# A small vision tower on one core: attention of the first feed-forward block on differences to key 0

### What does this kernel compute?

```python
sx = einsum('bsh,ndh->bnsd', x, hl_w) + hl_b[None, :, None, :]
pad = sx == 0
q = einsum('bnsd,neod->bneso', sx, wq)
k = einsum('bnsd,nod->bnso', sx, wk)
v = einsum('bnsd,nod->bnso', sx, wv)
causal = where(tril(ones((s, s), bool)), 0.0, -inf)
att = softmax(einsum('bnesd,bntd->bnest', q, k) * d ** 0.5 + causal, axis=-1)
qkv = where(pad[:, :, None], 0.0, einsum('bnest,bntd->bnesd', att, v))
out = transpose(qkv, (0, 1, 3, 2, 4)).reshape(b, nh, s, ne * d)
gs = softmax(einsum('bnsf,nef->bnse', out, gate_w) + gate_b[None, :, None, :], axis=-1)
mixed = einsum('bnsed,bnse->bnsd', out.reshape(b, nh, s, ne, d), gs)
resid = sx[arange(nh), arange(nh)]
hn = layernorm(mixed + resid, ln_g, ln_b)
```

### What was edited?

A softmax over keys doesn't change when the score of key 0 is taken from each score, and its weights add up to one. The new kernel forms the differences k(t) - k(0), v(t) - v(0) and gate(t) - gate(0), sets the score of key 0 to zero, and takes scores, gate sums and mixture over the 10 pairs with t from 1 to s. The terms of key 0 are added once: GpSimd adds the gate's terms to the gate bias, and one more matrix product adds v(0) in PSUM. Token 0 needs no scores: its weight is set to 1 at the start. VectorE now forms the score products of tokens 1, 2 and 3, and GpSimd those of token 4 alone (before: 0, 1, 2 and 3, 4). GpSimd takes the gate's differences and the base terms behind them and ahead of `iszero`, whose sum on ScalarE (ACT) stands ahead of the second group's exponential. The number of products of zeros behind the padding test falls from 42 to 26, and 6 stand in place of 10 ahead of it. The sums over experts of the mixture's weights take 2 reductions in place of 5.

```diff
-WARM_GATES = 42
+WARM_GATES = 26
...
+        sxv = kvg[:, :, 0:VW]
+        gt = kvg[:, :, VW:FW]
...
         def gate_products(engine, s):
-            n = (s + 1) * NE
-            return engine.tensor_tensor(gprod[s][:, 0:n, :].rearrange("b k (f h) -> b k f h", h=NH),
-                                        gt[:, 0:s + 1, :].rearrange("b t (e f h) -> b (t e) f h", e=NE, h=NH),
-                                        over(fp[:, s, 0:s + 1, :].rearrange("b t (e h) -> b (t e) h", h=NH), NE, 2),
+            return engine.tensor_tensor(gprod[s][:, 0:s * NE, :].rearrange("b k (f h) -> b k f h", h=NH),
+                                        dgt[:, 1:s + 1, :].rearrange("b t (e f h) -> b (t e) f h", e=NE, h=NH),
+                                        over(fp[:, s, 1:s + 1, :].rearrange("b t (e h) -> b (t e) h", h=NH), NE, 2),
                                         ALU.mult)
         def mixed_products(engine, t):
             return engine.tensor_tensor(mixp[:, t, t:S, :].rearrange("b s (n d) -> b s n d", n=NH),
-                                        over(sxv[:, t, D:2 * D].rearrange("b (n d) -> b n d", n=NH), S - t, 1),
+                                        over(dkv[:, t, D:2 * D].rearrange("b (n d) -> b n d", n=NH), S - t, 1),
                                         over(pc[:, t:S, t, :], DH, 3), ALU.mult)
+        def score_products(engine, s, q):
+            return engine.tensor_tensor(fprod[s][:, :, :].rearrange("b t (e c) -> b t e c", e=NE),
+                                        over(q.rearrange("b (e c) -> b e c", e=NE), s, 1),
+                                        over(dkv[:, 1:s + 1, 0:D], NE, 2), ALU.mult)
...
+            pool.wait_ge(dkv_ready, 3)
+            pool.wait_ge(fq_ready, 1)
+            score_products(G, S - 1, fq_last[:, :]).then_inc(fprod_ready, 1)
+            pool.wait_ge(kv_first, 1)
+            pool.wait_ge(kvg_ready, 3)
+            G.tensor_tensor(dgt[:, 1:S, :], gt[:, 1:S, :], over(gt[:, 0, :], S - 1, 1), ALU.subtract).then_inc(dgt_ready, 1)
+            G.tensor_tensor(gt_half[:, :], gt[:, 0, 0:2 * NC], gt[:, 0, 2 * NC:4 * NC], ALU.add).then_inc(pool_step, 1)
+            pool.wait_ge(pool_step, 1)
+            G.tensor_tensor(gt_first[:, :], gt_half[:, 0:NC], gt_half[:, NC:2 * NC], ALU.add).then_inc(pool_step, 1)
+            pool.wait_ge(pool_step, 2)
             pool.wait_ge(rows_in, 16)
...
+            for base in [gprod[s][:, s * NE, :] for s in range(1, S)] + [lg[:, 0, :]]:
+                last = G.tensor_tensor(base, gt_first[:, :], part(rows_sb, ROWS, "gate_b"), ALU.add)
+            last.then_inc(base_ready, 1)
             G.tensor_scalar(iszero[:, :, :], sxv[:, :, 0:D], 0.0, None, ALU.is_equal).then_inc(iszero_ready, 1)
-            pool.wait_ge(g_ready, 1)
             pool.wait_ge(fp_ready, 1)
-            gate_products(G, 4).then_inc(gprod_ready, 1)
+            gate_products(G, S - 1).then_inc(gprod_ready, 1)
             pool.wait_ge(pc_ready, 1)
-            for t in (2, 3, 4):
+            for t in (3, 4):
...
             pe.wait_ge(aT_lo, 2)
...
+            mm(bank[3][:, 0:FW], aT[:, 0, :], wf[:, 0:FW]).then_inc(kv_mm, 1)
+            mm(bank[6][:, 0:FW], aT[:, 1, :], wf[:, 0:FW]).then_inc(kv_mm, 1)
+            pe.wait_ge(prep_cp, 8)
+            w_q = wf[:, FW:FW + NE * D]
+            mm(bank[0][:, 0:NE * D], aT[:, 1, :], w_q).then_inc(fq_mm, 1)
+            mm(bank[4][:, 0:FW], aT[:, 2, :], wf[:, 0:FW])
+            pe.wait_ge(aT_hi, 2)
+            mm(bank[4][:, FW:2 * FW], aT[:, 3, :], wf[:, 0:FW]).then_inc(kv_mm, 1)
+            mm(bank[5][:, 0:FW], aT[:, 4, :], wf[:, 0:FW]).then_inc(kv_mm, 1)
+            mm(bank[7][:, 0:NE * D], aT[:, 4, :], w_q).then_inc(fq_mm, 1)
+            mm(bank[2][:, 0:NE * D], aT[:, 2, :], w_q).then_inc(fq_mm, 1)
+            mm(bank[1][:, 0:NE * D], aT[:, 3, :], w_q).then_inc(fq_mm, 1)
+            pe.wait_ge(fq_ready, 1)
             for s in range(S):
                 last = mm(bank[7][0:NH, s * D:(s + 1) * D], aT[:, s, 0:NH], wf[:, FW + NE * D:])
             last.then_inc(sxc_mm, 1)
-            pe.wait_ge(g_ready, 1)
+            pe.wait_ge(kvg_ready, 3)
             keep_warm(1, spare=5)
             pe.wait_ge(sxc_ready, 1)
             pe.wait_ge(onehot_in, 16)
...
                 last = mm(y_ps[:, :, n * DH:(n + 1) * DH], onehot_sb[:, n, :], sxc[:, :, n * DH:(n + 1) * DH],
                           start=(n == 0), stop=False, skip_group_check=True)
             last.then_inc(resid_mm, 1)
-            keep_warm(10)
+            keep_warm(4)
+            pe.wait_ge(resid_ready, 1)
+            mm(y_ps, aT[:, 0, :], over(wf[:, D:2 * D], S, 1), start=False, stop=False, skip_group_check=True)
+            keep_warm(2)
             pe.wait_ge(pads_ready, 1)
             mm(bank[4][0:1, 0:1], pads[:, :], ones_col[:, :]).then_inc(pads_mm, 1)
             keep_warm(WARM_GATES)
-            pe.wait_ge(resid_ready, 1)
-            for t, ready, n in ((0, mixp_dve, 1), (2, mixp_pool, 1), (1, mixp_dve, 2), (3, mixp_pool, 2), (4, mixp_pool, 3)):
+            for t, ready, n in ((1, mixp_dve, 1), (3, mixp_pool, 1), (2, mixp_dve, 2), (4, mixp_pool, 2)):
...
-            act.wait_ge(sxv_mm, 2)
...
+            act.wait_ge(dkv_ready, 1)
+            A.copy(kvg[:, 1, :], bank[6][:, 0:FW]).then_inc(kvg_ready, 1)
+            act.wait_ge(fq_mm, 2)
+            A.copy(fq_last[:, :], bank[7][:, 0:NE * D]).then_inc(fq_ready, 1)
+            act.wait_ge(dkv_ready, 2)
+            A.copy(kvg[:, 2:4, :], bank[4][:, 0:2 * FW].rearrange("b (s c) -> b s c", c=FW)).then_inc(kvg_ready, 1)
+            act.wait_ge(dkv_ready, 3)
+            A.copy(kvg[:, 4, :], bank[5][:, 0:FW]).then_inc(kvg_ready, 1)
             act.wait_ge(sxc_mm, 1)
             A.copy(sxc[:, :, :], bank[7][0:NH, 0:S * D].rearrange("b (s d) -> b s d", s=S)).then_inc(sxc_ready, 1)
             act.wait_ge(resid_mm, 1)
             A.copy(resid[:, :, :], bank[5][:, 0:S * D].rearrange("b (s d) -> b s d", s=S)).then_inc(resid_ready, 1)
-            exponent(2, fp[:, LO, 0:S0, :], fs[:, LO, 0:S0, :], scale=float(DH) ** 0.5)
+            exponent(2, fp[:, 1:3, 0:3, :], fs[:, 1:3, 0:3, :], scale=float(DH) ** 0.5)
             act.wait_ge(iszero_ready, 1)
             A.activation(iszero[:, :, :], iszero[:, :, :], ACT.Copy, accum_out=pads[:, :]).then_inc(pads_ready, 1)
             exponent(3, fp[:, HI, :, :], fs[:, HI, :, :], scale=float(DH) ** 0.5)
...
+            link(V.memset(fs[:, :, :, :], -1e30))
+            V.memset(fs[:, :, 0, :], 0.0)
+            V.memset(fp[:, 0, 0, :], 1.0)
...
-            dve.wait_ge(sxv_mm, 1)
-            V.tensor_copy(sxv[:, 0:2, :], bank[3][:, 0:2 * FW].rearrange("b (s c) -> b s c", c=FW)[:, :, 0:VW]
-                          ).then_inc(sxv_dve, 1)
...
+            def difference(tokens, src):
+                n = tokens.stop - tokens.start
+                return V.tensor_tensor(dkv[:, tokens, :], src, over(kvg[:, 0, 0:2 * D], n, 1), SUB)
+            dve.wait_ge(kv_mm, 1)
+            V.tensor_copy(kvg[:, 0, :], bank[3][:, 0:FW]).then_inc(kv_first, 1)
+            dve.wait_ge(kv_first, 1)
+            dve.wait_ge(kv_mm, 2)
+            difference(slice(1, 2), bank[6][:, 0:2 * D].unsqueeze(1)).then_inc(dkv_ready, 1)
+            dve.wait_ge(fq_mm, 1)
+            dve.wait_ge(dkv_ready, 1)
+            n_prod = {1: step(score_products(V, 1, bank[0][:, 0:NE * D]))}
+            dve.wait_ge(kv_mm, 3)
+            difference(slice(2, 4), bank[4][:, 0:2 * FW].rearrange("b (s c) -> b s c", c=FW)[:, :, 0:2 * D]
+                       ).then_inc(dkv_ready, 1)
+            dve.wait_ge(kv_mm, 4)
+            difference(slice(4, 5), bank[5][:, 0:2 * D].unsqueeze(1)).then_inc(dkv_ready, 1)
             def score_sums(s):
-                return V.tensor_reduce(fs[:, s, 0:s + 1, :].rearrange("b t c -> b (t c)"),
+                return V.tensor_reduce(fs[:, s, 1:s + 1, :].rearrange("b t c -> b (t c)"),
                                        fprod[s][:, :, :].rearrange("b t (c d) -> b (t c) d", d=DH), X, ADD)
-            blocks = ((LO, S0), (HI, S))
+            blocks = ((slice(1, 3), 3), (slice(3, 5), 5))
             def by_key(t, g):
                 return t[:, blocks[g][0], 0:blocks[g][1], :].rearrange("b s t c -> b s c t")
...
             def gate_sums(s):
                 return V.tensor_reduce(lg[:, s, :], gprod[s][:, :, :].rearrange("b k c -> b c k"), X, ADD)
-            for s in range(S0):
-                done(n_prod[s])
-                last = score_sums(s)
-            link(last)
+            done(n_prod[1])
+            score_sums(1)
+            for i, (s, bk) in enumerate(((2, 2), (3, 1))):
+                dve.wait_ge(fq_mm, 3 + i)
+                dve.wait_ge(dkv_ready, 2)
+                n_prod[s] = step(score_products(V, s, bank[bk][:, 0:NE * D]))
+            done(n_prod[2])
+            link(score_sums(2))
             n_max = step(key_max(0))
+            done(n_prod[3])
+            n_s3 = step(score_sums(3))
```

(72 more changed lines are left out.)

### Where does the old version spend its time?

One profiled execution on the slowest core, in us unless ns is written; L12 is line 12 of the kernel. 1 busy time (PEld: TensorE's weight loads), 2 busy tenths in 40 slices (PEclk: granted clock), 3 DMA queues, 4 the chain that ended last, 5 costly groups with the idle time before them and its releaser, 6 DMA issues.

```text
span 103.0 us, 1369 instructions
## 1 busy us (share of the span) xinstructions
PE 89.8 (87%) x479; PEld 60.2 (58%) x479; DVE 59.8 (58%) x185; ACT 29.8 (29%) x96; POOL 24.2 (24%) x34
## 2 busy tenths in 40 slices
PE   6979999999999999959996989899993879999800
PEld 2579799785396696334445447746453545888600
DVE  5100000468938329999886386677898971019991
ACT  4000011598113143130010340405600085815500
POOL 3000000072640029912006000140923400004400
PEclk9999999995569999999999999999999999999998
DMA  2999994000000000000000000000000000000002
GB/s 70 288 365 374 263 302 146 2 0 0 0 0 0 0 0 10 0 3 0 0 0 0 0 0 0 6 3 0 0 0 0 0 0 0 0 0 0 6 0 64
DMA packets 2637, 4.89 MB, mean 48 GB/s; under 512 B 472, under 2 KB 1472, under 8 KB 2630
## 3 DMA queue, kind: packets, MB, share of 16 engines
q1 hardware_dynamic: 2598, 4.80, 14.8%
q0 software_dynamic: 32, 0.00, 0.0%
HBM read 4.64 MB, written 0.16 MB: 47 GB/s over the span
## 4 chain that ended last, share of the span: by engine, by line
PE 52%; DVE 34%; ACT 4%; DMA 3%; issue 3%; SPq 1%; DVEq 0%; ACTq 0%
PE psum L425 49%; DVE ysum L1279 5%; DVE fs L1006 4%; DMA x_sb<-in_x 3%; PE psum L438 3%; DVE lg L1035 2%; DVE fprod L1001 2%; DVE yprod L1275 1%; DVE pvp L972 1%; DVE gprod L308 1%; ACT aT L710 1%; DVE prod L939 1%; DVE pc L1136 1%; DVE att L974 1%; DVE sc L943 1%
## 5 line engine op out<-in xcount | busy, mean ns | idle before, releaser
L425 PE MATMUL psum<-idle 128*128 128x512 bf16 x136 | 35.9, 404 | 1.0 <-DVE idle L890 1.0
L425 PEld LDWEIGHTS psum<-idle 128*128 128x128 bf16 x136 | 13.1, 102 | 15.5 <-issue 2.1
L425 PE MATMUL psum<-wt_sb,x_sb 128*128 128x128 f32 (+2 forms) x74 | 12.3, 329 | 0.7 <-DMA x_sb<-in_x 0.7
L425 PEld LDWEIGHTS psum<-wt_sb,x_sb 128*128 128x128 f32 x74 | 11.4, 232 | 2.1 <-DMA x_sb<-in_x 1.0
L906 DVE BATCH_NORM_STATS2 st<-h 128x6 f32<-128x64 f32 x16 | 2.4, 215 | 16.3 <-ACT h L765 16.1
L425 PE MATMUL psum<-wd_sb,gT 128*128 128x264 f32 (+3 forms) x44 | 9.3, 368 | 0.0
L360 POOL TENSOR_TENSOR prod<-q_sb,h 128x320 f32<-128x320 f32 x4 | 3.3, 854 | 23.1 <-ACT q_sb L730 23.1
L425 PEld LDWEIGHTS psum<-wd_sb,gT 128*128 128x128 f32 x44 | 8.0, 190 | 1.3 <-issue 0.2
L385 POOL TENSOR_TENSOR fprod<-fq_hi,sxv 128x1280 f32<-128x1280 f32 (+1 forms) x2 | 5.2, 2616 | 8.4 <-ACT fq_hi L798 8.4
L425 PE MATMUL psum<-pvp,ident 128*128 128x128 f32 (+1 forms) x28 | 4.6, 314 | 1.8 <-DVE pvp L970 1.6
L369 POOL TENSOR_TENSOR pvp<-v_sb,p 128x384 f32<-128x384 f32 (+1 forms) x4 | 4.5, 1132 | 6.5 <-DVE p L967 6.5
(11 more groups left out here) (201 smaller groups left out, 137.3 us busy)
## 6 DMA issues: line engine op xcount, KB each, us to landing
x_sb<-in_x SPq DMA_DIRECT2D x3, 384.0 KB, 4.5
wd_sb<-in_wd SPq DMA_DIRECT2D x1, 520.0 KB, 9.1
gate_rows_sb<-in_gate_rows SPq DMA_DIRECT2D x1, 512.0 KB, 8.6
x_sb<-in_x SPq DMA_DIRECT2D x1, 448.0 KB, 6.1
x_sb<-in_x SPq DMA_DIRECT2D x2, 192.0 KB, 5.7
wt_sb<-in_w_tok SPq DMA_DIRECT2D x1, 288.0 KB, 3.2
x_sb<-in_x SPq DMA_DIRECT2D x1, 256.0 KB, 7.1
wb_sb<-in_wb SPq DMA_DIRECT2D x1, 202.4 KB
```

The costliest lines, as they stand in the source:

```text
L425: return nc.tensor.matmul(o, lhsT, rhs, start=start, stop=stop, **k)
```

### How long did it take before?

| | before |
|---|---|
| timed executions | 103.57, 103.99, 106.01 us; median 103.99 us |
| the profiled execution, from its first to its last instruction (span) | 103.0 us |
| busy: PE / DVE / ACT / POOL | 89.8 / 59.8 / 29.8 / 24.2 us |
| chain that ended last, by engine | PE 52%, DVE 34%, ACT 4%, DMA 3%, issue 3% |
| keys and queries of this block, TensorE, from | 35.02 us |
| VectorE waits for queries ahead of its first score product | 1.93 us |
| scores, softmax and gate, VectorE, from 38.32 us to | 55.65 us |
| last product of the mixture, TensorE, ends | 57.09 us |
| granted TensorE clock from 34 to 66 us | 1.00 |

### What did the forecast say?

The prediction took VectorE to bound the kernel from the score products to the mixture's last matrix product. Its terms summed to a gain of 3.75 us; it forecast 100.1 us, between 98.9 and 102.0 us.

### Faster or slower?

The kernel now needs 3.6% less time.

The changed kernel took 100.12 us in the median of four executions (99.23 to 100.53 us). The ratio of its time to the kernel before is 0.964, 95% interval 0.956 to 0.972: faster by 2.8 to 4.4%. The ratios given here leave out executions in a slower state, which every kernel falls into at times. The predicted time was 100.1 us.

A forecast was written before the change was run, and what follows sets the result against it.

The forecast's parts named there:

- VectorE sets the pace: From the score products to the mixture's last matrix product, VectorE bounds the chain; shortening its list should shorten the whole.
- Score sums: VectorE's score sums: 2,560 numbers in place of 3,840, the row of 1,280 gone, put at 1.5 us.
- an earlier start: VectorE's first product, its sum and the differences fall into its 1.93 us wait for queries: 0.7 us more.
- The padding sum: ScalarE's padding sum, behind GpSimd's list ending near 43.3 us, may hold the second exponential by 0.3 us.
- the seven small sums: GpSimd's sums behind the gate differences and ahead of `iszero`, taken at about 0.15 us.
- The gate sums: Gate sums lose one group's worth of 336, 0.72 us, and a little in products: 0.9 us.
- The mixture's weights: Weights of the mixture lose about 0.45 us, mostly because two reductions replace five of 0.84 us.
- The mixture: TensorE's mixture products, 1.94 us, lose the one over all five tokens: about 0.5 us.
- The sum of the terms: Gains over the whole chain: 1.5 + 0.7 - 0.3 + 0.9 + 0.45 + 0.5 = 3.75 us.
- The zeros: TensorE's 26 products of zeros, about 0.22 us each, end near 50 us, ahead of the mixture at 51.5 us.
- The way to the other side: TensorE, idle between zeros and mixture, falls to its lower clock, giving back up to 4 us: about 104 us.

### Why was the prediction right?

The stage in question runs from TensorE's first key product of the block to ScalarE's square behind the mixture. The main cause of the measured gain is that VectorE, which sets the pace of this stage, no longer works on the five pairs with key 0. With all 15 pairs put back into the changed kernel, and the new dealing of products kept, the stage took 21.73 us, against 18.39 us with 10 pairs and 22.09 us in the kernel before. So 3.34 of the 3.70 us come with the pairs and 0.36 us with the new dealing of products, which fills VectorE's wait for queries with work.

Point by point:

- The step "VectorE sets the pace" was right. With 26 products of zeros in place of 42 in the old kernel, and nothing else changed, the mixture started 20.13 us after the first key product, the same as with 42, so there the zeros held nothing.
- Score sums were put at 1.5 us and an earlier start, in VectorE's wait for queries, at 0.7 us; to the last subtraction 2.35 us came off. But the 0.7 us are not the dealing's by itself: with all 15 pairs put back this part still took 10.90 of the old 11.14 us. Of the 2.11 us that came off with the pairs, 1.48 us are the sum over 1,280 numbers, and the other 0.6 us go with the products of key 0: in the new dealing VectorE forms 2,560 product numbers with them, and without them 1,536 as in the old kernel.
- The padding sum was said to hold the second exponential by 0.3 us; the exponential came 0.58 us behind the subtraction, in place of 0.03 us. The mechanism was right, the size too small: the seven small sums on GpSimd took 1.56 us, 0.19 to 0.25 us each, where about 0.15 us each had been taken. (The prediction's own terms gave no hold: GpSimd's list to 43.3 us and 0.55 us of padding sum end at 43.85 us, and a subtraction 2.2 us earlier than before at 46.16 - 2.2 = 43.96 us.) With the exponential ahead of the padding sum, it started 0.04 us behind the subtraction.
- The gate sums were to give 0.9 us and gave 0.74 us. The sums themselves shrank as expected, but the gate product that VectorE runs beside GpSimd took 0.83 us with 192 numbers, against 0.77 us with 256 before: fewer numbers bought nothing, since the time was spent beside the other engine. The product of 192 numbers took 0.35 us in the kernel before, where GpSimd ran no product beside it, and again in the kernel with the exponential ahead of the padding sum, where GpSimd's was the slow one. The gap ahead of the last gate sum also grew, from 0.12 to 0.23 us, for a reason that was not looked into.
- The mixture's weights were put at 0.45 us and gave 0.48 us. The mixture was put at 0.5 us, for TensorE's products alone, and these gave 0.51 us; the part gave 0.67 us, because VectorE's own first product shrank from 320 to 256 numbers (0.49 to 0.42 us) and the gap between it and TensorE's first from 0.14 to 0.05 us.
- The sum of the terms was 3.75 us and the stage shortened by 3.70 us. The errors of two terms too high (0.25 and 0.16 us) and three too low (0.15, 0.03 and 0.17 us) nearly cancel, so the closeness of the sum is partly luck. Two numbers also don't follow from the terms: 103.99 - 3.75 us is 100.24 us and not 100.1 us, and the mixture's start comes to 55.15 - 3.25 = 51.9 us and not 51.5 us.
- The zeros were said to end near 50 us, ahead of the mixture. This was wrong for the changed kernel: they ended at 51.17 us, together with VectorE's first mixture product at 51.13 us, because about six of them ran at a granted clock of 0.50. There was no slack left; with 42 zeros in the changed kernel the stage was 1.74 us longer.
- The way to the other side, a lower clock behind an idle TensorE, did not happen in the changed kernel's mixture (granted clock 1.00 from 51.2 to 60 us), but it is real: in the old kernel with 26 zeros the mixture's products took 3.64 us in place of 1.94 us, and the time from the first key product to the end rose from 68.0 to 70.5 us.

### What carries over to other kernels?

When one engine sets the pace through a list of short operations, the gain of doing less can be added up from the rows of those operations, part by part, with errors here of up to 0.25 us in a part; to see what it is made of, put the work back with zeros as data and keep the new order. Filler work on another engine is tuned to the length of that list and has to be shortened with it, neither before nor after: filler too long gave back 1.74 of 3.70 us, and filler cut alone cost 2.5 of 68.0 us. Small work that is moved off the pace-setting engine can return through an in-order queue, as a padding test ahead of an exponential did with 0.55 us.

### What did the runs show of the hardware?

Two products that start 0.03 us apart on VectorE and GpSimd, both reading two operands from SBUF, do not share the time evenly. Either VectorE's 192 numbers take 0.35 us, as they do with no product of GpSimd beside them, and GpSimd's 256 take 0.88 us; or GpSimd's take 0.65 us and VectorE's 0.83 us. The Trainium skill, page "SBUF — State Buffer", section "Who interferes with whom", states that VectorE instructions with two SBUF inputs contend with GpSimd instructions that read SBUF, and that "Issue order, not op shape, decides who blocks." The traces agree in that one pays for the other; that the first to issue wins these pairs do not show, since GpSimd's row starts 0.03 us earlier in both cases. In the kernel before, GpSimd's product of 320 numbers started 0.27 us earlier and took 0.75 us, and VectorE's of 256 took 0.77 us, which fits that sentence.

TensorE's granted clock fell to 0.50 within 4.39 us with no product, ahead of the mixture in the old kernel with 26 zeros, and stayed at 1.00 over a gap of 1.62 us ahead of the mixture in the kernel with the exponential ahead of the padding sum. The Trainium skill, page "TensorE: Matmul & The Clock Gate", section "What's actually happening", says that a gate sets the clock by how busy the engine has been, and the first of these rows agrees. The windows of the changed kernel also show a fall that none of the runs explains, behind a stretch (34.20 to 40.00 us) in which TensorE was busy for 5.57 of 5.80 us:

```profile
40.00:44.00 4.00, 3.67 (x10) 1.52 (x11) 3.23 (x9) 1.50 (x5) 2.96 (x9) 0.50 0.00 0
```

The kernel with 42 zeros, whose program is the same up to the zeros, has the like stretch at 1.00:

```profile
40.00:43.00 3.00, 1.34 (x7) 0.57 (x6) 2.44 (x8) 0.91 (x4) 2.19 (x8) 1.00 0.00 0
```

Ahead of it, from 33.50 to 40.00 us, TensorE was busy for 6.16 of 6.50 us. So the same list of work meets either clock from one execution to the next. In the changed kernel it took away the slack between zeros and mixture: at 1.00, with 0.22 us each, 26 zeros from 44.10 us would have ended near 49.9 us, by our estimate.
